# A two-layer decoder on one core: another order at the start of the state-space block, another hand-over of its first operands, and another entry into three late loops

**Profile.** The page is one execution under the profiler, slowest core; times in us unless marked ns, Lnnn a source line. Parts: engine busy times, 40 slices in busy tenths (PEclk is TensorE's granted clock), DMA queues, the critical chain, the costliest instruction groups (busy, mean ns, idle before and its releaser), DMA issues.

```text
span 505.0 us, 7196 instructions
## 1 busy us (share of the span) xinstructions
PE 423.4 (84%) x2724; PEld 256.2 (51%) x2732; DVE 310.4 (61%) x733; ACT 203.9 (40%) x259; POOL 142.2 (28%) x133
## 2 busy tenths in 40 slices
PE   0538989999999998799998867896768999979794
PEld 0207645444454466657668554445324455564493
DVE  4669976866777764325113689734996773237564
ACT  0565633233333331143333397670334445517400
POOL 3204656787767765101203000002000000014301
PEclk9868999999999999899999899899789999979898
DMA  8601000000023110600431500000000000010000
GB/s 299 246 19 55 1 2 1 1 1 1 0 75 135 42 43 14 228 16 25 92 46 29 74 13 2 3 2 1 1 1 2 1 3 3 1 31 2 0 1 21
DMA packets 7360, 19.37 MB, mean 38 GB/s; under 512 B 1751, under 2 KB 3127, under 8 KB 6807
## 3 DMA queue, kind: packets, MB, share of 16 engines
q1 hardware_dynamic: 7324, 18.91, 12.6%
HBM read 17.26 MB, written 1.15 MB: 36 GB/s over the span
## 4 chain that ended last, share of the span: by engine, by line
PE 56%; DVE 27%; issue 6%; POOL 5%; ACT 5%; DMA 1%; another core or an unknown queue 0%; DVEq 0%; POOLq 0%
PE ps L1228 53%; DVE ps L1081 4%; DVE mx_a L1085 2%; DVE ps L889 2%; DVE big L894 2%; POOL rstd L498 2%; POOL big L561 1%; ACT big L724 1%; DVE stats L797 1%; PE ps L1240 1%; PE ps L1601 1%; DVE big L966 1%; POOL big L568 1%; DVE normed L807 1%; DVE mid L825 1%
## 5 line engine op out<-in xcount | busy, mean ns | idle before, releaser
L1228 PE MATMUL ps<-big,late 128*32 128x256 f32 (+4 forms) x792 | 100.3, 381 | 11.3 <-DVE mx_x L1081 3.8
L1228 PE MATMUL ps<-late,big 128*128 128x128 f32 (+1 forms) x448 | 64.9, 277 | 3.4 <-DVE mx_x L1081 1.8
L750 ACT ACTIVATE big<-ps 128x1024 f32<-128x1024 f32 x48 | 48.9, 1024 | 39.3 <-PE ps L1228 39.0
L1228 PEld LDWEIGHTS ps<-big,late 128*32 128x32 f32 (+3 forms) x800 | 37.9, 115 | 51.1 <-issue 22.6
L496 POOL TENSOR_SCALAR vareps<-meanvar 128x4 f32<-128x4 f32 (+1 forms) x9 | 2.1, 231 | 212.1 <-DVE meanvar L800 212.1
L688 ACT ACTIVATE big<-ps 128x1024 f32<-128x1024 f32 x32 | 32.8, 1025 | 65.2 <-PE ps L1228 58.9
L1228 PEld LDWEIGHTS ps<-late,big 128*128 128x128 f32 (+1 forms) x448 | 45.0, 152 | 27.3 <-issue 20.6
L1081 DVE CUSTOM_DVE_ANT_0 ps<-ps,big 128x512 f32<-128x512 f32 x64 | 42.6, 716 | 10.5 <-PE ps L1228 7.5
L561 POOL TENSOR_TENSOR big<-big 128x512 f32<-128x512 f32 x32 | 41.0, 1283 | 28.1 <-DVE big L966 28.1
L966 DVE TENSOR_SCALAR big<-big 128x1024 f32<-128x1024 f32 x32 | 27.6, 863 | 33.3 <-ACT big L688 33.3
L1228 PE MATMUL ps<-ctx_r,attn_w 128*128 128x512 f32 x64 | 32.6, 618 | 0.7 <-ACT late L655 0.7
(11 more groups left out here) (246 smaller groups left out, 692.7 us busy)
## 6 DMA issues: line engine op xcount, KB each, us to landing
attn_w<-in_w_x SPq DMA_DIRECT2D x1, 2560.0 KB, 13.1
big<-parts_kx SPq DMA_DIRECT2D x18, 128.0 KB
late<-in_w_up SPq DMA_DIRECT2D x1, 2048.0 KB, 7.5
late<-in_w_dn SPq DMA_DIRECT2D x4, 512.0 KB, 3.8
attn_w<-in_w_up SPq DMA_DIRECT2D x1, 1024.0 KB, 7.1
attn_w<-in_w_dn SPq DMA_DIRECT2D x1, 1024.0 KB, 9.1
parts_kx<-ctx_r SPq DMA_DIRECT2D x1, 768.0 KB, 3.2
rowv<-in_rowv SPq DMA_DIRECT2D x1, 576.0 KB, 3.9
```

Of the source, the lines that this page charges most:

```text
L750: nc.scalar.activation(ex1[:, n % 3, :].rearrange("p (r n) -> p r n", r=2), ps[:, 2 * (n % 2):2 * (n % 2) + 2, :], ACT.Exp, scale=scale).t ...
L1228: return nc.tensor.matmul(o, lhsT, rhs, start=start, stop=stop, skip_group_check=shared)
```

**Old kernel.**

| what | value |
|---|---|
| median time of 3 runs | 506.44 us (505.37 to 507.49) |
| profiled execution: time, span | 506.76 us, 505.0 us |
| busy PE, DVE, ACT, POOL, share of the span | 84%, 61%, 40%, 28% |
| chain that ended last: PE, DVE, issue, POOL, ACT | 56%, 27%, 6%, 5%, 5% |
| first scan product until the last scan step's product | starts at 40.26 and 67.98, 1.85 us a step |
| product by C on GpSimd (L517) | 16, 1275 ns mean |
| small transfers of the later stacks (L424) | 12, issued from 31.61 for 8.33 us, 1.8 us to landing |
| row maxima of attention x (L1081) | 64, 716 ns mean, one each 0.65 us before the loop |
| mean granted TensorE clock | 0.948 |

**Reference program.**

```python
# sublayer 1: state-space block
xm = _ln(_ln(x, ln1_g, ln1_b), ln_g, ln_b)
x1 = xm @ w1_w + w1_b
xc = silu(depthwise_conv3(x1, conv_w))                 # over time
delta = softplus(xc @ dt_w + dt_b)
Bt, Ct = xc @ Bp_w + Bp_b, xc @ Cp_w + Cp_b
A = -exp(A_log)                                         # 128 x 16
h = exp(delta[..., None] * A) * h + delta[..., None] * Bt[:, None, :] * xc[..., None]   # scan over time
y = einsum('bdn,bn->bd', h, Ct) + D_p * xc
x + (y * silu(xm @ v1_w + v1_b)) @ w2_w + w2_b, then a GELU MLP of width 384
# sublayer 2: cross attention, 16 heads of 64, rotary keys, on layer_norm(context)
# sublayer 3: 8 experts, top 2
# sublayer 4: attention "a": 16 heads of 8, 256 keys
# sublayer 5: attention "x": 16 heads of 8, 512 context keys, masked
# both: softmax over keys of q.k, times v, output projection
# sublayer 6: router (sigmoid, 4 of 8 groups, top 6 of 32 experts), relu^2 experts and shared experts
```

**Patch.**

- The context's norm on DVE is taken apart: its statistics come before the convolution, its subtraction and scaling after it; PE transposes the normed context after the matmuls for delta, B and C.
- ScalarE loads its Identity table before the first transposes are done; the Exp table is loaded ahead of the scan and ahead of attention a.
- `|z|` is taken by ScalarE straight from PSUM with the bias; DVE adds the bias for its own use beside it.
- The third part of delta is made by GpSimd; the first stack of delta is gathered by ScalarE; the second stacks go by transfers like the later ones (18 instead of 12), and the step order and the groups of `y_of` are changed to fit.
- Products with no use (`idle_work`, 128x128 identity) stand ahead of the first transposes (20), before the wait for xc (10), and after the context's transposes (20).
- In both late attentions PE enters the loop when all but the last two of the rows ahead have been reduced, and those two use banks 6 and 7; attention x has 24 rows ahead instead of 29; the spreads come at other places.
- `EARLY` is 16 instead of 12.

```diff
@@ -272,8 +272,8 @@
         dve_own, act_own, pool_own = sem("dve_own"), sem("act_own"), sem("pool_own")
         S = {k: sem(k) for k in (
             "w1_ps", "v1_ps", "x1p_done", "conv_done", "xc_done", "gate_done",
-            "dt_ps", "z_done", "BC_ps", "BC_done", "negA", "lg_done", "delta_parts", "dx_parts",
-            "delta_quads", "dx_quads", "late_quads",
+            "dt_ps", "z_done", "BC_ps", "BC_done", "lg_done", "delta_parts", "dx_parts",
+            "delta_quads", "dx_quads", "second_quads", "late_quads",
             "spread_d", "spread_x", "dA_done", "dBx_done", "scan_done", "hC_done", "y_ps",
             "yv_done", "mo_ps", "res_ready", "x2_done", "ff_ps", "ff_act", "ff2_ps",
             "cxnT_ps", "cxnT_done",
@@ -311,13 +311,13 @@
-        ORDER = ([(q, i) for two in ((0, 1), (2, 3)) for i in range(2) for q in two]
+        ORDER = ([(0, 0), (0, 1), (1, 0), (1, 1), (2, 0), (3, 0), (2, 1), (3, 1)]
                  + [(q, i) for i in (2, 3) for q in range(4)])
-        SUMMED = ((0, 1, 4, 5), (2, 3, 6, 7), (8, 9, 10, 11), (12, 13, 14, 15))
+        SUMMED = ((0, 2, 4, 5), (1, 3, 6, 7), (8, 9, 10, 11), (12, 13, 14, 15))
         KEYS = {"a": T, "x": CS}
-        AHEAD = {"a": 24, "x": 29}
+        AHEAD = {"a": 24, "x": 24}
         def row_steps(L):
@@ -351,7 +351,9 @@
         def placed_slots(L):
             later = [(n, s) for n in range(B * (H // 4) * KEYS[L] // P) for s in later_slots(L, n)]
-            return ([(None, s, i % 4) for i, s in enumerate(first_slots(L))]
+            first = first_slots(L)
+            banks = [i % 4 for i in range(len(first) - 2)] + [6, 7]
+            return ([(None, s, bank) for s, bank in zip(first, banks)]
                     + [(n, s, 6 + i % 2) for i, (n, s) in enumerate(later)])
         def slots_beside(L, n):
@@ -362,8 +364,7 @@
             placed = placed_slots(L)
             at = [s for _, s, _ in placed].index(slot)
-            same = [s for n, s, bank in placed[:at]
-                    if bank == placed[at][2] and (n is None) == (placed[at][0] is None)]
+            same = [s for n, s, bank in placed[:at] if bank == placed[at][2]]
             return same[-1] if same else None
         UP1 = (2, 3, 0, 1)
@@ -417,13 +418,13 @@
             sp.dma_start(eb[:], a["eb"].partition_broadcast(P)).then_inc(ld["e1"], 16)
-            for kind, parts in enumerate(("delta_parts", "dx_parts")):
-                for q in (2, 3):
+            for q in (1, 2, 3):
+                for kind, parts in enumerate(("delta_parts", "dx_parts")):
                     for i in range(PARTS):
                         sp.wait_ge(S[parts], i + 1)
                         sp.dma_start(quads[32 * i:32 * i + 32, kind, q, :],
                                      dparts[32 * q:32 * q + 32, kind, i, :]
-                                     ).then_inc(S["late_quads"], 16)
+                                     ).then_inc(S["second_quads" if q == 1 else "late_quads"], 16)
             def spread_max(L):
@@ -503,9 +504,13 @@
             root("ln1")
             root("ln")
             root("ctx")
-            pool.wait_ge(ld["x"], 16)
+            pool.wait_ge(norm_out, normed_tiles("ctx"))
             pool.wait_ge(ld["rowv"], 16)
             nc.gpsimd.tensor_tensor(resid[:], x[:], rv4("w2_b"), ALU.add).then_inc(S["res_ready"], 1)
+
+            pool.wait_ge(S["delta_parts"], 2)
+            nc.gpsimd.tensor_tensor(dparts[:, 0, 2, :], dtmp[:, 0, :], dparts[:, 0, 1, :], ALU.subtract
+                                    ).then_inc(S["delta_parts"], 1)
             for s in range(NG):
                 pool.wait_ge(S["scan_done"], s + 1)
@@ -513,7 +518,7 @@
                     pool.wait_ge(S["BC_done"], 2)
                 if s >= 8:
-                    pool.wait_ge(S["y_ps"], 1 if s < 10 else 2)
+                    pool.wait_ge(S["y_ps"], 1 if s == 8 else 2)
                 nc.gpsimd.tensor_tensor(hC[:, s % 8, :], hs[:, s % 4, :], Cn[:],
                                         ALU.mult).then_inc(S["hC_done"], 1)
@@ -611,6 +616,8 @@
                 nc.scalar.activation(act_table[:], neghalf[:, 0:1], function)
             act.wait_ge(ld["vec"], 16)
+            act.wait_ge(consts, 1)
+            set_table(ACT.Identity)
             to_cols(xT[:], 0, "xT_ps", "xT_done", v("ln_g"), v("ln_b"), 1)
             act.wait_ge(S["w1_ps"], 1)
             act.wait_ge(consts, 9)
@@ -623,10 +630,11 @@
             nc.scalar.activation(xc[:], cv[:, 0, :], ACT.Silu).then_inc(S["xc_done"], 1)
             link(nc.scalar.activation(nA[:, 0, :], vec[:, VEC["A_log"][0]:VEC["A_log"][0] + NG],
                                       ACT.Exp))
-            nc.scalar.mul(nA[:, 1, :], nA[:, 0, :], -1.0).then_inc(S["negA"], 1)
-
+            link(nc.scalar.mul(nA[:, 1, :], nA[:, 0, :], -1.0))
+            act.wait_ge(S["dt_ps"], 1)
+            nc.scalar.activation(dtmp[:, 0, :], ps[:, 3, :], ACT.Abs, bias=v("dt_b")
+                                 ).then_inc(S["z_done"], 1)
             act.wait_ge(S["z_done"], 1)
-            link(nc.scalar.activation(dtmp[:, 0, :], cv[:, 1, :], ACT.Abs))
             link(nc.scalar.activation(dtmp[:, 1, :], dtmp[:, 0, :], ACT.Exp, scale=-1.0))
             nc.scalar.activation(dtmp[:, 2, :], dtmp[:, 1, :], ACT.Ln, bias=1.0
                                  ).then_inc(S["lg_done"], 1)
@@ -639,7 +647,12 @@
             for i in range(2):
                 to_cols(cxnT[:, i * 512:(i + 1) * 512], 6 + i, "cxnT_ps", "cxnT_done",
                         v("ctx_g"), v("ctx_b"), i + 1)
-            act.wait_ge(S["negA"], 1)
+            set_table(ACT.Exp)
+            act.wait_ge(S["delta_parts"], PARTS)
+            for i in range(PARTS):
+                ins = nc.scalar.activation(quads[32 * i:32 * i + 32, 0, 0, :], dparts[0:32, 0, i, :],
+                                           ACT.Copy)
+            ins.then_inc(S["delta_quads"], 1)
             def evac0(c, kind):
@@ -841,7 +855,14 @@
             layernorm("ln", summed[:], normed)
             dve.wait_ge(ld["cx"], 16)
-            layernorm("ctx", cx, cx)
+            k_ctx = NORMS.index("ctx")
+            for j in range(NC_TILES):
+                ins = nc.vector.bn_stats(stats[:, j, :], cx[:, j, :])
+            link(ins)
+            for j in range(NC_TILES):
+                ins = nc.vector.bn_aggr(meanvar[:, k_ctx, j, :], stats[:, j, :])
+            ins.then_inc(norm_var, 1)
+            dve.wait_ge(norm_var, k_ctx + 1)
             dve.wait_ge(ld["vec"], 16)
             dve.wait_ge(S["x1p_done"], 1)
@@ -851,36 +872,32 @@
                                                 cv3[:, 0], ALU.mult, ALU.add))
             nc.vector.scalar_tensor_tensor(cv3[:, 0], x1p[:, :, 2:T + 2], v("conv", 2), cv3[:, 1],
                                            ALU.mult, ALU.add).then_inc(S["conv_done"], 1)
+            dve.wait_ge(norm_rstd, k_ctx + 1)
+            for j in range(NC_TILES):
+                nc.vector.tensor_scalar(cx[:, j, :], cx[:, j, :], meanvar[:, k_ctx, j, 0:1],
+                                        rstd[:, k_ctx, j:j + 1], ALU.subtract, ALU.mult
+                                        ).then_inc(norm_out, 1)
+            dve.wait_ge(norm_out, normed_tiles("ctx"))
             dve.wait_ge(ld["rope0"], 16)
             nc.vector.tensor_scalar(rope0[:, 1, :], rope0[:, 1, :], v("rope_sign"), None,
                                     ALU.mult).then_inc(S["rope_signed"], 1)
             dve.wait_ge(S["rope_signed"], 1)
-            dve.wait_ge(S["dt_ps"], 1)
-            nc.vector.tensor_scalar(cv[:, 1, :], ps[:, 3, :], v("dt_b"), None, ALU.add
-                                    ).then_inc(S["z_done"], 1)
             dve.wait_ge(S["z_done"], 1)
+            link(nc.vector.tensor_scalar(cv[:, 1, :], ps[:, 3, :], v("dt_b"), None, ALU.add))
             dve.wait_ge(S["lg_done"], 1)
             link(nc.vector.scalar_tensor_tensor(dl[:, 0, :], cv[:, 1, :], 0.0, dtmp[:, 2, :],
                                                 ALU.max, ALU.add))
-            split(dl[:, 0, :], [dparts[:, 0, i, :] for i in range(3)], dtmp[:, 0, :],
-                  S["delta_parts"])
-
-            def quad(kind, q, done):
-
-                for i in range(PARTS):
-                    ins = nc.vector.tensor_copy(quads[32 * i:32 * i + 32, kind, q, :],
-                                                dparts[32 * q:32 * q + 32, kind, i, :])
-                ins.then_inc(S[done], 1)
-
-            dve.wait_ge(S["delta_parts"], PARTS)
-            quad(0, 0, "delta_quads")
+            nc.vector.tensor_copy(dparts[:, 0, 0, :], dl[:, 0, :]).then_inc(S["delta_parts"], 1)
+            dve.wait_ge(S["delta_parts"], 1)
+            link(nc.vector.tensor_tensor(dtmp[:, 0, :], dl[:, 0, :], dparts[:, 0, 0, :], ALU.subtract))
+            nc.vector.tensor_copy(dparts[:, 0, 1, :], dtmp[:, 0, :]).then_inc(S["delta_parts"], 1)
             dve.wait_ge(S["xc_done"], 1)
```

(40 more changed lines are left out.)

**Estimate beforehand.** DVE's order was taken to bound the start, PE's waits the late attentions and last experts. Gains 6.5 + 2.8 + 1.0 + 3.3 = 13.6 us from 506.4 gave 493.0 us, range 488.5 to 498.0.

**After the run.** The edit saved 2.8% of the run time.

The changed kernel takes 493.63 us (median of 6 runs, 490.7 to 494.82) against 506.97 us (median of 6, 505.11 to 510.05), a ratio of 0.9723 with a 95% interval of 0.9676 to 0.9769: 13.3 us less. The profiled execution took 493.01 us, its span is 491.2 us against 505.0, the mean granted TensorE clock 0.973 against 0.948.

The account below looks back on a forecast made before the run.

Parts of the forecast that it names:

- The start: Everything up to the scan: first scan product 9 us earlier, less 1.5 and 1 us taken back, net 6.5 us.
- the convolution behind its own input: At the start on DVE: x1p at 16.2 and xc done at 19.1 us instead of 23.66.
- ScalarE's part of the softplus: At the start: Abs straight from PSUM and a warmer PE end it at 24.3 us instead of 30.33.
- The first scan product: On DVE at the start of the scan: at about 31.3 us instead of 40.26, 9 us earlier.
- GpSimd's third part: Before the scan: delta's third part, about 1.3 us for DVE's 0.69, runs beside DVE's split and copies.
- the small transfers: In the scan: twelve queue behind six others, 0.6 us each, before the fifth step; costs 1.5 us.
- the earlier sums over states: In the scan: y_of one step earlier, PE waits for GpSimd's 1.27 us product; costs 1 us.
- Attention x: Last attention: PE enters its loop after 22 rows instead of 29, 4.2 us earlier; net 2.8 us.
- the price inside: In the last attention's loop: five more rows cost PE about 0.27 us each, 1.4 us.
- Attention a: The attention before the last: the same earlier loop entry gives 1 us.
- The last experts: PE idles 3.28 us; four of six remaining hidden matmuls, 0.86 us each, fit into that time: 3.3 us.
- The strongest way to end slower: Transfers and idle matmuls hold the scan 12 us instead of 2.5, late loops eat 3.3 us: about 509.5 us; slower 0.02.

**Why the prediction was right in its sum, and where its steps were off.**

**The main cause.** The gain of 13.3 us comes from three separate places where waiting is taken out of the chain. In the traces of the two kernels, whose spans differ by 13.8 us, the start is 6.4 us shorter, the last attention 4.0 us and the last experts 3.9 us; 0.5 us of this is lost in between. Undoing one part at a time showed each: with the context's norm put back ahead of the convolution the kernel took 5.5 us longer, with the entries into both attention loops put back 7.1 us, with twelve hidden blocks ahead of the router's weights instead of sixteen 3.1 us. With the start alone changed it took 0.990 of the time before. Each of these kernels' times carries an interval of about 2.5 us on either side, and the parts add up to more than the gain, so that the sizes of the parts are taken from the traces. The prediction had 493.0 us and these three places. That its sum came within 0.6 us is in part luck: the last attention brought more than forecast, the one before it nothing, and two steps of the start missed in opposite ways.

**The start: 6.5 us forecast, 6.39 measured, with two steps off that cancel.** The forecast had the convolution behind its own input instead of behind the context's norm, a preloaded table and faster products. All three show: the convolution starts at 16.45 us instead of 20.93, the table is there ahead of the first eviction, and ScalarE's part of the softplus ends at 24.27 instead of 30.33, as forecast (24.3). The order on DVE is the largest piece. With the norm ahead of the convolution and all else changed, the convolution came 3.50 us later and the scan's last product by C 5.6 us later, of which 0.88 us is a collision of the convolution with a GpSimd sum that no other of the kernels shows. The other 0.98 us of the convolution's 4.48 come from a move that the forecast did not name: the same sum no longer runs beside the norm, which took 3.11 us with it and 2.14 without. Without the products that have no use, the last product by C came 1.4 us later.

The first scan product was forecast at 31.3 us and came at 32.22. The step that failed is the one that let GpSimd's third part run beside DVE at no price:

```profile
26.64 0.69 DVE L895 TENSOR_TENSOR mid<-mid 128x512 f32<-128x512 f32 x1
26.80 1.53 POOL L512 TENSOR_TENSOR mid<-dtmp,mid 128x512 bf16<-128x512 f32 x1 [4.59 <-DVE mid L893]
...
27.36 1.26 DVE L830 CAST mid<-mid 128x512 bf16<-128x512 f32 x1
```

In this timeline of the changed kernel DVE's cast takes 1.26 us; the other three of its shape take 0.43. It ends at 28.62, 0.29 us behind GpSimd's subtraction (28.33). So GpSimd's part cost DVE 0.83 us, more than the 0.69 that it took over. The Trainium skill, page "SBUF — State Buffer", section "Who interferes with whom", says that a DVE cast in a two-port mode and a GpSimd operation exclude each other, and that whichever comes second waits until the first is done. The trace agrees with that rule: the cast stands in it from 27.36, after GpSimd's start, and ended only after GpSimd's end.

The second step that was off lies inside the scan: the forecast took back 2.5 us for the small transfers and for the earlier sums over states, and 1.65 us were lost (31.37 us from the first product to the last product by C, instead of 29.72). The changed kernel's timeline has the holes:

```profile
34.71 0.70 DVE L906 TENSOR_TENSOR ps<-ps,mid 128x512 f32<-128x512 f32 x1 [0.54 <-PE ps L1245]
...
40.04 0.59 PE L1245 MATMUL ps<-big,sel 96*128 96x512 bf16 x2 [1.81 <-DMA big<-mid]
...
40.67 0.70 DVE L906 TENSOR_TENSOR ps<-ps,mid 128x512 f32<-128x512 f32 x1 [0.31 <-PE ps L1245]
...
45.86 1.06 PE L1245 MATMUL ps<-big,sel_y 128*32 128x512 f32 x8 [0.95 <-POOL big L522]
...
48.49 0.70 DVE L906 TENSOR_TENSOR ps<-ps,mid 128x512 f32<-128x512 f32 x1 [0.33 <-PE ps L1245]
```

A step without a hole takes 1.85 us. The second product comes 2.49 us after the first (0.64 lost), since PE first does eight products of the next stage, in 1.92 us at a granted clock of 0.50 where the next eight take 1.11; the fifth comes 0.39 late, because PE waited 1.81 us for the last of the eighteen small transfers; the ninth 0.41 late, because PE waited 0.95 us for GpSimd's product before a sum. The forecast named the last two, at 1.5 and 1 us, and DVE lost under half a microsecond at each: PE works up to two steps ahead of DVE and hid the rest. It did not name the first. The first product came 0.9 us later than forecast and the scan lost 0.85 us less: that the two cancel is luck. Taken together the new hand-over of the first operands is worth nearly nothing: with the old one put back the first product came 1.97 us later, the last product by C 0.32 us later, and the kernel took 493.80 us against 493.63.

**Attention x: 2.8 us forecast, at least 4.0 measured.** The forecast let PE in after 22 rows, 4.2 us earlier, and paid 1.4 us for five rows inside the loop. The entry came 4.6 us earlier counted from the first row maximum. Over eight profiles the entry took 20.5 to 20.6 us from that maximum in the three with the old entry and 16.0 us in the five with the new one. The step that was mis-sized is the price inside, 1.4 us for the rows moved there. From the first exponential to the output's eviction the loop took 66.45 us before and 67.4 and 67.6 us in two further profiles with the old entry; with the new entry it took 67.07 in the changed kernel's profile and 65.45 to 65.52 in four others. The rows cost nothing net in the loop, because the old entry had waits of its own there. In the kernel before, PE waited 4.0 us inside the loop for row maxima, 3.0 us of it before it could transpose them; with only the old entries put back it was 3.6 us. With the new entry these waits are gone, and 2.1 us of waiting for DVE's splitting of the maxima stand in their place. The clock, which the forecast left out, adds to the spread: in the changed kernel's own profile TensorE ran at the lower level (0.50) in a stretch at 369 to 372 us, right at the loop's start, which is where its 1.6 us over the four others lie. So the gain in the two traces, 4.0 us, is the low side; against the four others it is 5.6 us. With the old entry put back the 7 us around the loop's entry ran at a granted clock of 0.51, after PE had waited 1.80 us for row maxima. Whether the old entry brings this about is not shown: it happened at two of three old entries and at one of five new ones. The clock in the rows ahead of the loop did not set the entry, which came after 16.0 us at a granted clock of 1.00 and of 0.89 alike.

**Attention a: 1.0 us forecast, nothing gained.** The forecast gave it the same earlier entry. From the first row maximum to the output's eviction the old entry took 45.81, 45.73 and 46.55 us in three profiles, the new one 45.72 us in one and 46.28 to 46.29 in four. The change also puts one more spread (PE's and ScalarE's copying of the queries or keys of four heads to their places) ahead of the first row: from the second spread's eviction to the first row maximum it takes 3.16 us where it took 2.64. Counted from that eviction the old entry took 48.4 to 49.2 us and the new one 49.4 to 49.5, so that attention a lost 0.2 to 1.1 us. The step that failed is that PE's order lets it profit. The changed kernel's timeline:

```profile
308.27 1.02 ACT L749 ACTIVATE late<-ps 128x1024 bf16<-128x1024 f32 x1 [0.57 <-PE ps L1245]
309.35 0.61 PE L1245 MATMUL ps<-big,late 128*128 128x256 bf16 x4 [1.12 <-ACT late L749]
310.25 1.05 PE L1245 MATMUL ps<-late,big 128*128 128x256 bf16 x8 [0.28 <-DVE mx_a L1102]
```

and the same entry with both attention entries put back:

```profile
309.83 1.05 PE L1244 MATMUL ps<-late,big 128*128 128x256 bf16 x8 [1.56 <-DVE mx_a L1101]
```

The last two rows now use the banks of the spreads, so PE stands 1.12 us until ScalarE has evicted the last spread, then does the two rows, and only then the first scores. The wait for row maxima falls from 1.56 us to 0.28, and the wait for ScalarE takes what it gave up.

**The last experts: 3.3 us forecast, 3.9 us in their own stretch, about 3.2 net.** The forecast filled PE's idle time with four more hidden blocks. That idle time ahead of the transposes fell from 3.28 to 0.50 us, and from the combination weights to the first routed product it takes 5.62 us instead of 9.47. With twelve blocks and all else changed PE idled 3.28 us again, and the stretch took 9.79 us. About 0.65 us goes back ahead of the weights: a DVE product over 128 elements takes 0.94 us beside GpSimd's squares, 0.29 us with twelve blocks.

**The strongest way to end slower** that the forecast named, transfers and useless products holding the scan by 12 us, did not come, but a small piece of it exists. With the start alone changed, the identity landed at 6.76 us instead of 5.66; the twenty products then held PE until 14.24 and moved the whole scan by 1.3 us.

What stays open: why the stretches of low clock fall where they do. Between the scan's last product by C and the second spread of attention a, where the change adds only a table load of ScalarE, the eight profiles took 223.7 us (three: the changed kernel, the one with the start alone and the one with the old attention entries) or 224.9 to 225.1 us (five, the kernel before among them); the second group has twice as much time at the lower level in it. So the 0.78 us that the table of stretches shows ahead of attention a is 1.3 us of clock less the 0.5 us of the added spread. Open, too, are the prices of the preloaded tables and of the absolute value taken from PSUM, which were never put back by themselves.

**What to carry to other kernels.**

On an engine that carries the chain, put work with slack behind work that others wait for: moving one norm of 2.1 us behind the convolution let the convolution start 3.5 us earlier, while the whole new hand-over of operands was worth 0.3 us. Price an operation given to GpSimd with the DVE instruction that stands beside it, and check that what is won ahead of a loop is not given back by the loop's first steps. A PE queue that idles ahead of a wait can take any independent products, but they should end before the data can come: fillers behind a transfer end as late as the transfer makes them.

**What the runs showed of the hardware that was not expected.**

- DVE operations took longer beside a GpSimd operation in four places: a cast of 0.43 us took 1.26 us beside GpSimd's subtraction, a two-input step of the convolution 1.63 us instead of 0.75, a small product 0.94 us instead of 0.29, and the context's norm 3.11 us instead of 2.13. In the second GpSimd's sum was longer, too (1.51 us instead of 1.27).
- A table load of ScalarE took 1.28 us (16.33 to 17.61), and the next activation started at 17.63. The Trainium skill, page "ScalarE: Activation LUTs", section "What ACT_TABLE_LOAD costs", gives about 1283 ns for the load, with which the trace agrees, and about 1380 ns of drain on top; no such drain shows in this trace, where the engine goes from the eviction before (ending at 16.32) through the load into the next one with gaps of 0.02 us at most.
- The same code takes 1.2 to 1.4 us more or less in a stretch of 224 us between executions, by how long TensorE's granted clock stands at the lower level in it (0.50). A difference of 1 us in a long PE stretch was readable only across several profiles.
